# A cross-attention and a decoder block on one core: softmax sums from ones beside the values, a third stream, and preparation among the first turn's work

### What does this kernel compute?

```python
def _L0_xattn_ref(x, context, Wq, Wk, Wv, Wo, bo, gamma, beta):   # 16 heads of 64
    h = _layernorm(x, gamma, beta)
    Q, K, V = heads(h @ Wq), heads(context @ Wk), heads(context @ Wv)
    attn = softmax(Q K^T) * 64 ** -0.5
    return x + (attn V) @ Wo + bo

def _decoder_block(x, enc, ...):                                  # 16 heads of 16
    q, k, v = split(_layernorm(x, ln1) @ qkv_w + qkv_b)
    x = x + softmax(causal and key mask of q k^T * 0.25) v @ proj_w + proj_b
    q, k, v = _layernorm(x, ln2) @ q_w + q_b, enc @ k_w + k_b, enc @ v_w + v_b
    x = x + softmax(key mask of q k^T * 0.25) v @ out_w + out_b
    return x + gelu(_layernorm(x, ln3) @ mlp1_w + mlp1_b) @ mlp2_w + mlp2_b

x = _L0_xattn_ref(x, ctx_768, ...)       # x (32, 128, 256), ctx_768 (32, 128, 192), float32
return _decoder_block(x, ctx_768, ...)   # MLP 256 -> 1024 -> 256
```

### What does the change do?

Three things. The free half of each strip holds ones instead of zeros, and each head is multiplied by itself, so that one set of 32 matmuls gives values and sums of both parities; ScalarE and VectorE then bring values and sums together, VectorE inverts the sums and swaps the halves of the strips, and GpSimd multiplies. The MLP of the decoder, with its norm, becomes a third stream C that runs one turn later than B, with tiles of its own. And the preparation becomes a stream P in the first turn, among the work of the first attention, which waits only for the weights that it uses; the loads of the later weights are issued in another order. The waits for free banks are gathered per unit. The order of work and the banks are drawn anew on all engines.

```diff
-        PRE, MORE, LAST = range(3)
+        PRE0, PRE1, MORE, LAST1, LAST2 = range(5)
+        ALIVE = {PRE0: ("AP",), PRE1: ("AB", "AP"), MORE: ("ABC", "ABC"), LAST1: ("BC", "ABC"), LAST2: ("C", "BC", "ABC")}
...
+            def divide_out(i, u):
+                pool.wait_ge(S["turned"], at("turned", i, u + 1))
+                nc.gpsimd.tensor_tensor(outT[:, u % 2], outT[:, u % 2], sumT[:, u % 2], ALU.mult).then_inc(S["mu"], 1)
...
+            def odd_parts(i, u):
+                act.wait_ge(S["pv"], at("pv", i, u + 1))
+                if u >= 2:
+                    act.wait_ge(S["pr"], at("pr", i, u - 1))
+                nc.scalar.activation(sumT[:, u % 2], bank("pv", u)[:, D:2 * D], ACT.Copy, scale=halves[:, 0:1]) \
+                    .then_inc(S["odd"], 1)
+                nc.scalar.activation(outT[:, u % 2], bank("pv", u)[:, D:2 * D], ACT.Copy, scale=halves[:, 1:2]) \
+                    .then_inc(S["odd"], 1)
...
             def recips(i, u):
-                dve.wait_ge(S["sm"], at("sm", i, u + 1))
-                if u >= 2:
-                    dve.wait_ge(S["pr"], at("pr", i, u - 1))
-                nc.vector.reciprocal(recT[:, u % 2], bank("sm", u)[:, 0:D]).then_inc(S["iv"], 1)
-
-            def scale_out(i, u):
-                dve.wait_ge(S["pv"], at("pv", i, u + 1))
+                dve.wait_ge(S["odd"], at("odd", i, 2 * u + 2))
+                nc.vector.scalar_tensor_tensor(out=sumT[:, u % 2], in0=bank("pv", u)[:, 0:D], scalar=halves[:, 1:2],
+                                               in1=sumT[:, u % 2], op0=ALU.mult, op1=ALU.add).then_inc(S["merged"], 1)
+                nc.vector.scalar_tensor_tensor(out=outT[:, u % 2], in0=bank("pv", u)[:, 0:D], scalar=halves[:, 0:1],
+                                               in1=outT[:, u % 2], op0=ALU.mult, op1=ALU.add).then_inc(S["merged"], 1)
+                dve.wait_ge(S["merged"], at("merged", i, 2 * u + 1))
+                nc.vector.reciprocal(sumT[:, u % 2], sumT[:, u % 2]).then_inc(S["iv"], 1)
+
+            def turn_sums(i, u):
                 dve.wait_ge(S["iv"], at("iv", i, u + 1))
-                nc.vector.tensor_tensor(recT[:, u % 2], bank("pv", u)[:, 0:D], recT[:, u % 2], ALU.mult) \
-                    .then_inc(S["mu"], 1)
+                nc.vector.memset(wait_pad[:, 2:3], 0.0)
+                nc.vector.stream_shuffle(sumT[:, u % 2], sumT[:, u % 2], list(range(16, 32)) + list(range(16))) \
+                    .then_inc(S["turned"], 1)
...
-            nc.vector.memset(v1[:], 0.0)
-            nc.vector.memset(v2[:], 0.0)
+                nc.vector.memset(v1[:], 1.0)
+                nc.vector.memset(v2[:], 1.0)
...
-            def strips(dst, values, u):
-                for t in range(T1):
-                    for p in range(2):
-                        for s in range(4):
-                            m = nc.tensor.matmul(dst[STRIP * s:STRIP * s + STRIP, t * T:(t + 1) * T], values(8 * t + 2 * s + p),
-                                                 pts[:, s, 2 * t + p, :], start=(p == 0), stop=(p == 1))
-                return m
-
-            def sums(i, u, mode):
-                free("sm", u, mode)
-                pe.wait_ge(S["ex"], at("ex", i, 4 * u + 4))
-                strips(bank("sm", u), lambda h: ones[:, h % 2].rearrange("p q d -> p (q d)"), u).then_inc(S["sm"], 1)
-
             def weigh(i, u, mode):
...
-                strips(bank("pv", u), lambda h: v[:, b, h, :], u).then_inc(S["pv"], 1)
+                for p in range(2):
+                    for t in range(T1):
+                        for s in range(4):
+                            m = nc.tensor.matmul(heads("pv", u)[STRIP * s:STRIP * s + STRIP, 2 * p + t, :],
+                                                 v[:, b, 8 * t + 2 * s + p, :], pts[:, s, 2 * t + p, :], start=True, stop=True)
+                m.then_inc(S["pv"], 1)
...
+            def turn_x3(h, b, mode):
+                free("x3T", b, mode)
+                pe.wait_ge(S["xhat3"], at("xhat3", h, b + 1))
+                for k in range(KT):
+                    m = nc.tensor.transpose(bank("x3T", b)[:, k * T:(k + 1) * T], xhat3[:, b, k * P:(k + 1) * P], ident[:])
+                m.then_inc(S["x3T"], 1)
...
             def keys0(j, n, mode):
+                if is_first(j):
+                    pe.wait_ge(S["w_lo_done"], 1)
                 free("k0", n, mode)
...
+                if "B" in ALIVE[mode][0]:
+                    weigh(i, 0, mode)
+                if "P" in ALIVE[mode][0]:
+                    fold_queries0(mode)
+                if "A" in ALIVE[mode][0]:
+                    queries0(j, 0, mode)
+                    queries0(j, 1, mode)
+                if "B" in ALIVE[mode][0]:
+                    scores_turned(i, 1, mode)
+                    values1(i, 1, mode)
+                if "P" in ALIVE[mode][0]:
+                    fold_queries_keys(mode)
+                if "A" in ALIVE[mode][0]:
+                    scores0(j, 0, mode)
...
-            pe.wait_ge(S["w_lo_done"], len(WEIGHTS))
+            turn(None, None, 0, PRE0)
             pe.wait_ge(S["prepared"], 1)
-
-            turn(None, 0, PRE)
-            with nc.Fori(0, TURNS - 1, engines=(pe.engine,), hint_back_edge=True) as i:
-                turn(i, i + 1, MORE)
-            turn(TURNS - 1, None, LAST)
+            turn(None, 0, 1, PRE1)
+            with nc.Fori(1, TURNS - 1, engines=(pe.engine,), hint_back_edge=True) as i:
+                turn(i - 1, i, i + 1, MORE)
+            turn(TURNS - 2, TURNS - 1, None, LAST1)
+            turn(TURNS - 1, None, None, LAST2)
```

More of the change, by code:

```diff
@@ L173, in decoder_kernel @@
         nmax0_t = sb("nmax0_t", [P, 4, 4])
-        sum0_t = sb("sum0", [P, 4, 4])
         rec0 = sb("rec0", [P, 4, 4])
         nmax_t = sb("nmax_t", [P, T1, 4, 2, HD1])
+        x0_h, x0_l = split_pair("x0", [P, KT, TOK])
+        c_h, c_l = sb("cT_hi", [P, 2, TOK], F32R), sb("cT_lo", [P, TOK], F32R)
+        k0 = sb("k0", [P, T0 // 2, TOK])
+        v0 = sb("v0", [P, PAIR, H // 2, HD0])
+        q0 = sb("q0", [P, T0 // 2, TOK])
+        oT_h = sb("oT_hi", [P, T0 // 2, T], F32R)
+        with ExitStack() as first:
+            probs0 = sb("probs0", [P, 3, 4, T], stack=first)
+            pts0_t = sb("pts0_t", [P, 2, 4, T], stack=first)
+            oT_l = sb("oT_lo", [P, T0 // 2, T], F32R, first)
+        g_h, g_l = split_pair("g", [P, 2, 2, TOK])
+        g_f = sb("g_f", [P, 2, 2, TOK])
         with ExitStack() as stack:
@@ L187, in decoder_kernel @@
             place = sb("place", [P, 32], stack=stack)
[L188 to L219, removed]
+        k2 = sb("k2", [P, 2, T1, TOK])
+        v1 = sb("v1", [P, PAIR, H, STRIP])
+        v2 = sb("v2", [P, PAIR, H, STRIP])
+        outT = sb("outT", [P, 2, D])
+        sumT = sb("sumT", [P, 2, D])
+        k1 = sb("k1", [P, 2, T1, TOK])
+        pts = sb("pts", [P, 4, 4, T])
+        q1 = sb("q1", [P, PAIR, 2, T1, T])
+        h3_h, h3_l = split_pair("h3", [P, KT, TOK])
+        xhat3 = g_f[:, 1]
+        prow = probs0[0:40, 0, 0, :]
         banks = [ctx.enter_context(nc.psum_tensor(f"bank{n}", [P, 512], F32)) for n in range(8)]
@@ new lines, in decoder_kernel @@
+        use("k0", 1, 7, "k0_done", 2, "A")
+        use("s", 0, 5, "nmax", 1, "B")
+        use("s", 1, 1, "nmax", 2, "B")
+        use("s", 2, 0, "nmax", 3, "B")
+        use("s", 3, 6, "nmax", 4, "B")
+        use("up", 0, 2, "gelu", 2, "C")
+        use("up", 1, 5, "gelu", 4, "C")
+        use("up", 2, 3, "gelu", 6, "C")
+        use("s", 4, 7, "nmax", 5, "B")
+        use("s", 5, 6, "nmax", 6, "B")
+        use("s", 6, 0, "nmax", 7, "B")
+        use("s", 7, 1, "nmax", 8, "B")
+        use("mT", 0, 5, "aug", 1, "B")
@@ new lines, in decoder_kernel @@
+        use("q2", 1, 1, "q_split", 4, "B")
+        use("sT", 8, 0, "ex", 9, "B")
+        use("sT", 9, 3, "ex", 10, "B")
+        use("sT", 10, 5, "ex", 11, "B")
+        use("sT", 11, 6, "ex", 12, "B")
+        use("rows", 0, 1, "rows_out", 1, "P")
+        use("w0", 0, 7, "res0", 2, "A")
+        use("s", 12, 2, "nmax", 13, "B")
+        use("s", 13, 0, "nmax", 14, "B")
+        use("s", 14, 1, "nmax", 15, "B")
+        use("s", 15, 4, "nmax", 16, "B")
+        use("pv0", 2, 5, "ol0", 3, "A")
@@ L389, in raw, with is_first @@
             return v, [(v, w.rearrange("(k p) n -> p k n", p=P))]
+        def is_first(pair):
+            return isinstance(pair, int) and pair == 0
         SCALED = dict(wq="g0", up="g3")
@@ L437, in _ @@
                 sp.dma_start(wpo[:, n], a[name].rearrange("(k p) n -> p k n", p=P)).then_inc(S["wpo_loaded"], 16)
+            for n in range(4, len(NAMES)):
+                sp.wait_ge(S["w_lo_done"], n - 3)
+                if NAMES[n] == "down":
+                    sp.wait_ge(S["folded"], 1)
+                load_weights(n, NAMES[n])
             load_masks(0)
@@ L440, in _ @@
             load_rows(1)
-            with nc.Fori(2, TURNS, engines=(sp.engine,), hint_back_edge=True) as t:
+            rows_read(1)
```

(289 more changed lines are left out.)

1178 lines of the change are left out of this document (529 added, 649 removed).

### What does the profiler show before the change?

One profiled execution on the slowest core, in us unless ns is written; L12 is line 12 of the kernel. 1 busy time (PEld: TensorE's weight loads), 2 busy tenths in 40 slices (PEclk: granted clock), 3 DMA queues, 4 the chain that ended last, 5 costly groups with the idle time before them and its releaser, 6 DMA issues.

```text
span 1452.3 us, 46703 instructions
## 1 busy us (share of the span) xinstructions
PE 1346.7 (93%) x18091; PEld 1198.7 (83%) x18107; DVE 1008.5 (69%) x2435; ACT 766.1 (53%) x1786; POOL 312.7 (22%) x426
## 2 busy tenths in 40 slices
PE   2689999999999999999999999999999999999966
PEld 1568898888889888888888888888888888888856
DVE  4436867676776868677686767768686777867664
ACT  3055556555564655556465555645565555546412
POOL 3021312212221221122122122212212221312200
PEclk9999999999999999999999999999999999999988
DMA  7100000000100000010000000010000001000000
GB/s 226 38 16 18 2 25 3 9 19 2 26 2 25 3 9 19 2 26 2 25 3 9 19 6 22 2 26 2 16 12 9 19 2 26 2 11 2 9 3 8
DMA packets 41686, 25.50 MB, mean 18 GB/s; under 512 B 24188, under 2 KB 40096, under 8 KB 41504
## 3 DMA queue, kind: packets, MB, share of 16 engines
q1 hardware_dynamic: 40896, 22.04, 5.6%
q0 software_dynamic: 608, 0.54, 0.1%
HBM read 18.38 MB, written 4.19 MB: 16 GB/s over the span
## 4 chain that ended last, share of the span: by engine, by line
PE 89%; issue 3%; ACT 3%; DVE 2%; POOL 1%; DMA 1%; SPq 0%; POOLq 0%; ACTq 0%; DVEq 0%
PE bank L1238 26%; PE bank L1475 9%; PE bank L1258 7%; PE bank L1378 6%; PE bank L1265 6%; PE bank L1318 5%; PE bank L1338 5%; PE bank L1465 5%; PE bank L1500 4%; PE bank L1437 4%; PE bank L1327 4%; PE bank L1401 2%; PE bank L1429 2%; PE bank L1679 1%; PE bank L1371 1%
## 5 line engine op out<-in xcount | busy, mean ns | idle before, releaser
L669 ACT ACTIVATE pts<-bank,key_add 128x512 f32<-128x512 f32 x256 | 156.8, 688 | 126.3 <-PE bank L1465 125.0
L522 POOL TENSOR_TENSOR rstd_t<-vare,minus_half 128x1 f32<-128x1 f32 x96 | 54.4, 566 | 733.8 <-DVE vare L804 733.6
L516 POOL TENSOR_TENSOR probs<-probs,rec 128x512 f32<-128x512 f32 x128 | 135.7, 1060 | 269.8 <-DVE rec L840 268.2
L907 DVE TENSOR_REDUCE nmax_t<-bank 128x4 f32<-128x512 f32 x256 | 163.0, 685 | 30.6 <-PE bank L1437 30.6
L624 ACT ACTIVATE probs<-bank,nmax_t 128x128 f32<-128x128 f32 x512 | 144.5, 383 | 17.6 <-DVE nmax_t L833 16.1
L632 ACT ACTIVATE pts_t<-bank 128x512 f32<-128x512 f32 x128 | 76.6, 598 | 111.6 <-PE bank L1327 111.6
L833 DVE TENSOR_REDUCE nmax_t<-bank 128x4 f32<-128x512 f32 x128 | 86.4, 687 | 56.2 <-PE bank L1318 56.2
L925 DVE RECIPROCAL recT<-bank 128x256 f32<-128x256 f32 x64 | 112.3, 1754 | 16.9 <-PE bank L1475 16.9
L898 DVE TENSOR_SCALAR q<-bank,halves_q,half_bias 128x128 f32<-128x128 f32 x256 | 87.4, 404 | 26.9 <-PE bank L1378 25.2
L838 DVE TENSOR_REDUCE sum<-probs 128x4 f32<-128x512 f32 x128 | 85.3, 666 | 14.0 <-ACT probs L624 13.7
L1318 PE MATMUL bank<-k,q 64*128 64x128 f32 x1024 | 74.1, 284 | 17.2 <-ACT pts L669 14.9
(11 more groups left out here) (207 smaller groups left out, 3972.2 us busy)
## 6 DMA issues: line engine op xcount, KB each, us to landing
x_in<-in_x_dram SPq DMA_DIRECT2D x16, 256.0 KB, 3.0
out_dram<-xres SPq DMA_DIRECT2D x32, 128.0 KB, 2.4
c_in<-in_ctx_dram SPq DMA_DIRECT2D x16, 192.0 KB, 3.3
stage<-in_L_xattn_mlp_w_dram SPq DMA_DIRECT2D x2, 1024.0 KB, 6.8
c_in<-in_ctx_dram SPq DMA_DIRECT2D x16, 64.0 KB, 2.2
stage<-in_L_xattn_Wq_dram SPq DMA_DIRECT2D x1, 1024.0 KB, 10.5
stage<-in_L_xattn_Wo_dram SPq DMA_DIRECT2D x8, 128.0 KB, 9.7
m_in<-in_mask_BxS_bf_dram SPq DMA_DIRECT2D x64, 16.0 KB, 5.9
```

What stands on the lines that cost most here:

```text
L516: nc.gpsimd.tensor_tensor(probs0[:, g % 3], probs0[:, g % 3], rec0[:, g % 4, :].unsqueeze(2).to_broadcast([P, 4, T]), ALU.mult) \
L669: nc.scalar.activation(pts[:, s].rearrange("p h q -> p (h q)"), bank("sT", 4 * u + s)[:], ACT.Exp, bias=key_add[:, u // 2, u % 2:u % 2 + 1 ...
L907: nc.vector.tensor_reduce(nmax_t[:, :, s, :, 0], bank("s", 4 * u + s)[:].rearrange("p (t r k) -> p t r k", t=T1, r=2), AX, ALU.max, negate ...
```

### What were the times without the change?

| what | us |
|---|---|
| median of three runs | 1453.59 (1450.67 to 1454.27) |
| the profiled execution, its own time | 1454.04 |
| its span in the profile | 1452.3 |
| TensorE busy | 1346.7 (93%) |
| VectorE busy | 1008.5 (69%) |
| ScalarE busy | 766.1 (53%) |
| GpSimd busy | 312.7 (22%) |

### What did the forecast say?

TensorE was taken to bound the kernel, busy 81.88 of 84 us in a loop turn. The terms summed as 1453.6 - 60 - 22 - 6 - 12 = 1354 us, range 1330 to 1384.

### Did it help?

Run time went down by 7.3%.

1348.78 us median of four runs (1346.72 to 1349.41) against 1453.93 us, now also the median of four: a ratio of 0.9275, 95% interval 0.9257 to 0.9293. The profiled execution took 1349.41 us, its span is 1347.7 us.

What follows compares the result with a forecast made beforehand.

Steps and rivals of the forecast that it cites:

- Sums: Decoder attention units: removing the separate products with ones saves TensorE 0.94 us in each of 64, 60 us in all.
- Engines beside TensorE: Loop turn: added copies, merges and swaps bring VectorE to about 65 of 79 us, still not the bound.
- the way to the slower side: Weighting to projection: longer chain idles TensorE 1.7 us in each of 64 units, about 1460 us; slower given 0.02.
- The head: Before the loop: first attention starts at about 22 us, so the loop starts at 92 us for 114, 22 less.
- The loop's waits: Loop turns: three streams fill at most the 2.1 us TensorE idles in a turn, 12 us in all.
- The ends: Kernel's end: last MLP still runs alone, but the MLP before it fills last decoder attention's waits, 6 us less.

### Why was the prediction right?

The main cause: the 2048 strip matmuls for the softmax sums are gone from an engine that idled only 2.1 us in a turn of 84. Put back into the finished kernel, by doing each weighting twice, they cost 75 us of the 105 that the change won, and a turn of the loop goes from 78.27 to 83.17 us, near the 83.75 of before. But the saving was a gain only in the new order of work, with the MLP as filling: the ones alone in the old order made the kernel 219 us slower, and with the projections moved behind more of the first attention's work it was still 133 us slower.

- Sums, forecast 60 us, at 0.94 us for each of 64 units. The size was right for the matmuls themselves, 3.7 us a turn when put back. Another 1.2 us a turn came with them in the longer program, as waits of TensorE for nothing that the profile shows.
- Engines beside TensorE, forecast not to bind. VectorE went from 61.43 of 84 us to 64.50 of 78, as estimated, so busy share was judged rightly. What was underrated was latency: from the weighting to the quotient 5.84 us instead of 2.46, through ScalarE, two merges, a reciprocal of 1.74 us that no longer runs beside a matmul group, a swap and GpSimd. The prediction named this as the way to the slower side, with 1.7 us a unit and 1460 us. With the ones as the only change TensorE waited 2.67 us at each projection, and the clock fell as well: 1668 us. With the projections moved behind more of the first attention's work it was still 1585 us. In the kernel after, 7.35 us of other products stand between a weighting and its projection, and no such wait is left in the loop.
- The head, forecast 22 us, was 35.1. With the preparation put first again the kernel took 1371.32 us and its first decoder turn began at 101.96 us instead of 79.56: 22.4 us are the overlap that the prediction counted. The other 12.7 us it left out: the preparation alone had become shorter, mostly because TensorE waited 22.7 us for loads in it instead of 33.0. In the kernel after, the first attention began at 15 us, where the prediction took about 22, and took 64.5 us with the preparation among its work, where it took 70.
- The loop's waits, forecast 12 us: TensorE's idle time in a turn fell from 2.1 to 0.65 us, some 20 us in 14 turns, so the step was too small.
- The ends, forecast 6 us less beside the sums because the MLP one turn late would fill waits of the last decoder attention, were the step that failed: they came out with the wrong sign. The first decoder turn without an MLP beside it and the last two turns took 77.58 and 94.81 us, 172.4 together, against 165.2 for the last loop turn and the tail of before; taking out two turns' sums by 3.76 us each, that is 14.7 us more, not 6 less.
  - The last decoder turn, up to the last MLP, took 77.95 us instead of 64.75, although its sums were gone. The MLP beside it filled no waits on balance: TensorE was busy 54.36 us of it instead of 43.18, at a clock of 0.79 instead of 0.86, and idled 23.6 us instead of 21.6. Its waits at the projections rose from 1.6 to 6.2 us, so the longer chain that the loop hides shows here. How much of the 13.2 us each of these made, no run separates.
  - The first decoder turn, whose MLP had moved out, was hardly shorter than a turn of the loop, 77.58 us for 78.27: TensorE idled 7.5 us of it, 3.4 of them in one wait for nothing that the profile shows, at a clock of 0.91. The loop itself behaves alike: with the MLP's matmuls cut from 96 to 16 in a turn, 9.4 us of TensorE's work, the turn fell by 0.54 us, for waits, mostly for VectorE's row maxima, and a clock of 0.95 took their place. More matmuls taken out of the MLP would thus win next to nothing; for other matmuls of the loop this is not shown.

That the sum came within 6 us of the measured time is partly luck: the head and the loop's waits gave some 21 us more than forecast, while the ends took about as much the other way; some 4 us, 0.3 us in a turn of the loop, no term explains.

Open is whether an order drawn for two streams alone could carry the longer chain: two such orders were measured, and better ones may exist.

### What carries over to other kernels?

When a matmul group is folded into another, ask what ran beside the removed group: here a reciprocal did, and its time came onto the path. A saving on the busiest engine is real only if enough independent work stands between the new chain's start and its consumer; count that work in the order of the engine's instructions, in microseconds, before drawing the sum. A stage that runs without the stream that fills its waits need not be shorter: here the first decoder turn, without the MLP, took 77.58 us where a turn with it took 78.27.

### What did the runs show of the hardware?

A few microseconds of waits can cost more than themselves, when the granted clock falls behind them. In the first decoder turn of the kernel after, the 32 strip matmuls of the scores take 0.95 us; then TensorE waits 3.36 us for nothing that the profile shows, and 29 matmuls of the next such group take 1.81 us. The clock of the window from 80 to 100 us is 0.83, a mix of the two levels, 2.4 and 1.2 GHz. These lines are from the chain of waits:

```profile
90.51 0.95 PE bank L1613 x32
91.45 3.36 issue
...
95.86 1.81 PE bank L1613 x29
```

The Trainium skill, "TensorE: Matmul & The Clock Gate", section "What's actually happening", says that a gate in front of the array sets its clock by how busy the engine has lately been; the trace agrees, 0.95 us against 1.81. With the ones as the only change the loop's clock was 0.93 to 0.97 where it had been 1.00, and TensorE, with an estimated 3.8 us less work in a turn, was busy 85.43 us in one turn of 97.46, where it had been busy 81.88 of 84.
